# Two-layer transformer block on one core: maxima of the attention stage spread over the slot, and set-up moved out of the delta stage

### What is the reference?

```python
q = q.reshape(bs, seq, NH, HD).transpose(0, 2, 1, 3)
k = jnp.repeat(k, rep, axis=1)
v = jnp.repeat(v, rep, axis=1)
scores = jnp.einsum('bhqd,bhkd->bhqk', q, k) / jnp.sqrt(jnp.float32(HD))
probs = jax.nn.softmax(scores, axis=-1)
out = jnp.einsum('bhqk,bhkd->bhqd', probs, v)
...
ga = (2 * (ga >= 0) - 1) * jnp.maximum(jnp.abs(ga), 0.25)
```

### What does the change do?

In attention a slot's first maximum is issued between the third score and the value products, the second behind the fourth score and the transposes. The maxima are moved in the turn: the last 8 of a unit (`t` from 24) are computed in the first four slots of the next turn. The transposes of the maxima move from slots 9 and 1 to slots 13 and 5, the splitting into parts takes three reductions rather than six, and the DMA of the second half's parts falls in the next turn. In the opening, the delta stage's first weights are loaded and its tiles cleared; the delta stage loses these. The gate's clamp has one instruction fewer, and layer 1's half of it is done by GpSimd in turn 1 of attention.

```diff
+    def load(self, sp, A, loaded):
+
+        src = A["L0_attn_W_qkvz"].rearrange("(k p) n -> p k n", p=P)
+        sp.dma_start(self.w_qkv[:], src[:, :, 0:QKV]).then_inc(loaded, 16)
+        for j in range(2):
+            sp.dma_start(self.taps[j][:].rearrange("p a b -> p (a b)"), A["conv_w"][:, 8 * j:8 * j + 8]).then_inc(loaded, 16)
+        sp.dma_start(self.w_z[:], src[:, :, QKV:QKV + RATIO * P]).then_inc(loaded, 16)
+        sp.dma_start(self.w_out[:, 0].rearrange("p (r n) -> p r n", r=RATIO),
+                     A["L0_attn_W_out"].rearrange("(h r e) n -> e h r n", e=P, r=RATIO)[:, 0]).then_inc(loaded, 16)
+        sp.dma_start(self.norm_w[:], A["norm_w"]).then_inc(loaded, 16)
+
+    def clear(self, pool, sh, cleared):
+
+        for tile in (sh.raw[:, :, :, 0:3], self.r_blk[:], self.r_inv[:], self.z_pair[:], self.state[:], sh.y[:]):
+            pool.memset(tile, 0.0).then_inc(cleared, 1)
+
...
+            sh.delta.load(sp, A, ld_delta)
...
-                dve.tensor_copy(mag[q][:], gate_ps[n][:]).then_inc(sgn, 1)
-                dve.wait_ge(sgn, 4 * n + 2)
-                dve.scalar_tensor_tensor(mag[q][:], mag[q][:], -1.0, mag[q][:], ALU.mult, ALU.max).then_inc(sgn, 1)
-                dve.wait_ge(sgn, 4 * n + 3)
-                dve.tensor_scalar(mag[q][:], mag[q][:], 0.25, None, ALU.max).then_inc(sgn, 1)
-                dve.wait_ge(sgn, 4 * n + 4)
+                dve.tensor_scalar(mag[q][:], gate_ps[n][:], -1.0, 0.25, ALU.mult, ALU.max).then_inc(sgn, 1)
+                dve.wait_ge(sgn, 3 * n + 2)
+                dve.tensor_tensor(mag[q][:], mag[q][:], gate_ps[n][:], ALU.max).then_inc(sgn, 1)
+                dve.wait_ge(sgn, 3 * n + 3)
...
+            dve.wait_ge(ld_masks, 16)
+            sh.delta.identities(dve, sh, ones_in)
+            for n in range(2):
...
+            sh.delta.clear(pool, sh, cleared)
...
+            for n in (2, 3):
+                act.wait_ge(gps, n + 1)
+                act.activation(sh.gate[:].rearrange("p l g b d -> p (l g b d)")[:, n * 512:(n + 1) * 512], gate_ps[n][:], ACT.Copy).then_inc(raw_out, 1)
...
-            weights(0)
-            load_taps(0, 0)
-            load_taps(0, 1)
-            weights_z(0)
-            weights_out(0)
+            sp.sem_inc(ld_wqkv, 16)
+            sp.sem_inc(ld_taps[0], 16)
+            sp.sem_inc(ld_taps[1], 16)
+            sp.sem_inc(ld_wz, 16)
+            sp.sem_inc(ld_wout, 16)
...
-            act.wait_ge(ld_const, 16)
-            act.wait_ge(dve_init, 1)
...
-            dve.memset(raw[:, :, :, 0:3], 0.0)
-            dve.memset(state[:], 0.0)
-            dve.memset(r_blk[:], 0.0)
-            dve.memset(r_inv[:], 0.0)
-            dve.memset(z_pair[:], 0.0)
-            for l in COMPACT:
-                dve.tensor_copy(z_neg[l][:].rearrange("p (m n) -> p m n", m=M), ident.unsqueeze(1).to_broadcast([P, M, P]))
-            for b in range(NB):
-                rows = slice(SB * b, SB * (b + 1))
-                dve.tensor_copy(head_cols(r_first[rows]), ident[rows, rows].unsqueeze(1).to_broadcast([SB, M, SB]))
-            dve.wait_ge(ld_const, 16)
-            dve.tensor_scalar(norm_w[:], norm_w[:], float(P) ** 0.5, None, ALU.mult)
-            dve.memset(y[:], 0.0).then_inc(dve_init, 1)
-            dve.wait_ge(dve_init, 1)
...
+LEAD = 12
 BUF = 3
 RING = 3
 ENTRIES = []
 for slot in range(SLOTS):
     ENTRIES += [("s", slot, h) for h in range(4)]
-    ENTRIES += {1: [("max1",)], 3: [("out1",)], 9: [("max0",)], 11: [("out0",)]}.get(slot, [])
+    ENTRIES += {3: [("out1",)], 5: [("max1",)], 11: [("out0",)], 13: [("max0",)]}.get(slot, [])
 
 
 def attention_phase(nc, A, sh, sem):
...
         def cycle(u):
 
             return u // BUF + 1
+
+        def lead(u, t):
+
+            t += 2 * LEAD
+            return (u - 1, t) if t < 2 * SLOTS else (u, t - 2 * SLOTS)
 
         def ring(u, p, entry):
 
...
                     load_low(u + 1)
                 if u == 1:
                     sh.f1.load(sp, A)
-                if cur:
-                    for h in range(QH):
-                        sp.wait_ge(nmax, (2 * u + h + 1) * 6)
+                for h, v, there in ((1, u - 1, prev), (0, u, cur)):
+                    if there:
+                        sp.wait_ge(nmax, (2 * v + h + 1) * 6)
                         for k in range(PARTS):
-                            sp.dma_start(q_rows[p][DATA + k:DATA + k + 1, h].rearrange("a h (q t) -> a (h q) t", t=P),
-                                         max_part[k][h][:]).then_inc(ld_m[p][h], 16)
+                            sp.dma_start(q_rows[v % BUF][DATA + k:DATA + k + 1, h].rearrange("a h (q t) -> a (h q) t", t=P),
+                                         max_part[k][h][:]).then_inc(ld_m[v % BUF][h], 16)
 
             turns(sp, body)
 
...
                         pool.wait_ge(mm_pv, (u - (BUF - 1)) * SLOTS)
                     pool.tensor_tensor(v_unit[p][:], sh.v_aug[:, bass.ds(b * CH, CH), bass.ds(g, 1), :].rearrange("p c a d -> p (c a) d"),
                                        sh.masks[:, 5 * P:5 * P + 32].unsqueeze(1).to_broadcast([P, KC, 32]), ALU.mult).then_inc(vcp, 1)
+                if u == 1:
+                    sh.f1.gates(pool, sh)
                 if u == 2:
                     sh.f1.fold(pool, sh)
 
...
 
                 def maximum(t):
 
-                    if not cur:
+                    v, t = lead(u, t)
+                    if not 0 <= v < UNITS:
                         return
+                    buf, low = v % BUF, v % 2
+                    if t == 0:
+                        pe.wait_ge(ld_q[buf], 288 * cycle(v))
+                        pe.wait_ge(ld_k[buf], 144 * cycle(v))
+                        if v > 0:
+                            pe.wait_ge(ld_low[low], 24 * 16 * ((v - 1) // 2 + 1))
                     hq, h, qt = t // 16, t // 4 % 4, t % 4
-                    if prev or t >= 2:
-
-                        pe.wait_ge(red, 32 * u + t - 1)
+                    if v > 0 or t >= 2:
+
+                        pe.wait_ge(red, 32 * v + t - 1)
                     cols = slice(qt * P, (qt + 1) * P)
-                    if u == 0:
+                    if v == 0:
                         for hf in range(T // 512):
-                            mm = pe.matmul(m_ps[t % 2][:, hf * 512:(hf + 1) * 512], q_rows[p][0:DATA, hq, h, cols],
-                                           k_rows[p][0:DATA, hf * 512:(hf + 1) * 512], start=True, stop=True)
+                            mm = pe.matmul(m_ps[t % 2][:, hf * 512:(hf + 1) * 512], q_rows[buf][0:DATA, hq, h, cols],
+                                           k_rows[buf][0:DATA, hf * 512:(hf + 1) * 512], start=True, stop=True)
                     else:
-                        pe.matmul(m_ps[t % 2][:, 0:512], q_rows[p][0:64, hq, h, cols], k_rows[p][0:64, 0:512], start=True, stop=True)
-                        mm = pe.matmul(m_ps[t % 2][:, 512:T], q_low[u % 2][64:P, hq, h, cols], k_low[u % 2][64:P, :], start=True, stop=True)
+                        pe.matmul(m_ps[t % 2][:, 0:512], q_rows[buf][0:64, hq, h, cols], k_rows[buf][0:64, 0:512], start=True, stop=True)
+                        mm = pe.matmul(m_ps[t % 2][:, 512:T], q_low[low][64:P, hq, h, cols], k_low[low][64:P, :], start=True, stop=True)
                     mm.then_inc(mm_m, 1)
 
                 def scores(slot, h):
...
                         mm = pe.transpose(ring(u, p, entry)[:, t * P:(t + 1) * P], out_t[hq][:, t * P:(t + 1) * P], ident)
                     mm.then_inc(o_tr, 1)
 
-                if cur:
-                    pe.wait_ge(ld_q[p], 288 * cycle(u))
-                    pe.wait_ge(ld_k[p], 144 * cycle(u))
-                    if u > 0:
-                        pe.wait_ge(ld_low[u % 2], 24 * 16 * ((u - 1) // 2 + 1))
                 if not prev2 and not prev:
                     pe.wait_ge(ld_one, 16 * BUF)
                 for slot in range(SLOTS):
                     for h in range(3):
                         scores(slot, h)
+                    maximum(2 * slot)
                     attend(slot)
                     scores(slot, 3)
 
-                    if slot == 1 and prev:
-                        turn_max(u - 1, 1, ("max1",))
                     if slot == 3 and prev2:
                         turn_out(u - 2, 1, ("out1",))
-                    if slot == 9 and cur:
-                        turn_max(u, 0, ("max0",))
+                    if slot == 5 and prev:
+                        turn_max(u - 1, 1, ("max1",))
                     if slot == 11 and prev:
                         turn_out(u - 1, 0, ("out0",))
-                    maximum(2 * slot)
+                    if slot == 13 and cur:
+                        turn_max(u, 0, ("max0",))
                     maximum(2 * slot + 1)
 
             turns(pe, body)
...
                         dve.tensor_tensor(neg_max[hq][:], neg_max[hq][:], max_part[k - 1][hq][:], ALU.subtract).then_inc(nmax, 1)
 
                 for t in range(2 * SLOTS):
```

(101 more changed lines are left out.)

### What does the profiler show before the change?

How to read it: one execution, slowest core, us unless ns; L and a number is a source line. 1 busy time by engine, 2 the same in 40 slices (tenths; PEclk the granted TensorE clock), 3 DMA queues, 4 the chain that set the end, 5 groups by cost and what they waited for, 6 DMA issues and landing times. The chain is left out here.

```text
span 3989.2 us, 93718 instructions
## 1 busy us (share of the span) xinstructions
PE 3820.2 (96%) x29128; PEld 2114.9 (53%) x29128; DVE 3248.4 (81%) x6996; ACT 3046.6 (76%) x9828; POOL 1036.9 (26%) x1653
## 2 busy tenths in 40 slices
PE   6999999999999999999999999998888999998999
PEld 5566666666666666566666666665712222222555
DVE  6888888888888888888888888887678999994332
ACT  3888888888888888888888888887546878787221
POOL 1233333333333333333333333332303000000221
PEclk8999999999999999999999999999979999999999
DMA  2111110111111111110111101110132122220000
GB/s 87 28 33 32 32 38 22 37 32 32 29 31 38 32 31 28 32 38 27 32 32 32 38 22 38 32 32 24 30 72 51 28 29 36 33 28 1 6 6 11
DMA packets 155745, 126.70 MB, mean 32 GB/s; under 512 B 61841, under 2 KB 131921, under 8 KB 155250
## 3 DMA queue, kind: packets, MB, share of 16 engines
q1 hardware_dynamic: 155634, 125.30, 12.9%
HBM read 83.39 MB, written 6.29 MB: 22 GB/s over the span
## 5 line engine op out<-in xcount | busy, mean ns | idle before, releaser
L2004 ACT ACTIVATE probs<-s_ps 128x512 f32<-128x512 f32 x1024 | 555.4, 600 | 200.0 <-PE s_ps L1936 176.2
L2071 DVE TENSOR_REDUCE row_max<-m_ps 128x1 f32<-128x1024 f32 x512 | 606.9, 1215 | 62.1 <-PE m_ps L1926 55.0
L1292 POOL TENSOR_TENSOR gated<-o,z_silu 128x512 f32<-128x512 f32 x128 | 162.3, 1268 | 1605.3 <-DVE o L1162 1591.8
L1055 DVE SCALAR_TENSOR_TENSOR conv<-raw,taps,conv 128x512 f32<-128x512 f32 x768 | 550.0, 744 | 0.0
L593 PE MATMUL bank<-h_res,w_qkv 128*128 (+1 forms) x1024 | 509.1, 620 | 11.5 <-DMA w_qkv<-in_L_attn_W_qkvz 9.1
L1111 DVE COPY_PREDICATED z_neg<-block_masks_sb,bank 128x512 f32<-128x512 int32 x512 | 373.5, 730 | 147.0 <-PE bank L671 137.1
L932 ACT ACTIVATE r_blk<-bank 32x128 f32<-32x128 f32 x1536 | 405.5, 264 | 13.4
L1936 PE MATMUL s_ps<-raw 75*128 75x512 bf16 x1024 | 316.4, 388 | 12.1 <-DMA raw<-max_part 7.9
L768 PE MATMUL bank<-w_out,o_t 128*128 (+1 forms) x1024 | 277.8, 394 | 0.8 <-ACT o_t L981 0.8
L645 PE MATMUL bank<-w_z,h_in 128*128 128x256 f32 x1024 | 278.1, 394 | 0.0
L1952 PE MATMUL pv_ps<-probs,v_unit 128*32 128x512 f32 x2048 | 275.2, 609 | 1.1 <-ACT probs L2004 0.7
(11 more groups left out here) (293 smaller groups left out, 8673.8 us busy)
## 6 DMA issues: line engine op xcount, KB each, us to landing
h_in<-h_res SPq DMA_DIRECT2D x128, 256.0 KB
decay<-gate_sums SPq DMA_DIRECT2D x128, 256.0 KB, 3.4
raw<-qk_rows SPq DMA_DIRECT2D x288, 32.0 KB
w_qkv<-in_L_attn_W_qkvz SPq DMA_DIRECT2D x16, 512.0 KB
q_low<-qk_rows SPq DMA_DIRECT2D x240, 32.0 KB
w_z<-in_L_attn_W_qkvz SPq DMA_DIRECT2D x16, 256.0 KB
w_out<-in_L_attn_W_out SPq DMA_DIRECT2D x16, 256.0 KB
qk_rows<-qk_parts SPq DMA_DIRECT2D x16, 192.0 KB, 2.4
```

The source lines that it names most:

```text
L1055: dve.scalar_tensor_tensor(conv[j][:, a], src, w, conv[j][:, a], ALU.mult, ALU.add).then_inc(dve_conv, 1)
L2004: act.activation(probs[slot % 2][:, h, :], ring(u, p, ("s", slot, h))[:], ACT.Exp, scale=float(HD) ** -0.5).then_inc(exp, 1)
L2071: dve.tensor_reduce(row_max[hq][:, t % 16:t % 16 + 1], m_ps[t % 2][:], AX.X, ALU.max).then_inc(red, 1)
```

### How long did it take before?

| what | before |
| --- | --- |
| time, median of 3 runs | 3986.51 us (3985.92 to 3988.38) |
| time of the profiled execution | 3991.06 us |
| its span | 3989.2 us |
| TensorE, VectorE, ScalarE, GpSimd busy | 3820.2, 3248.4, 3046.6, 1036.9 us |
| last instruction of the opening on VectorE | 71.00 us |
| first product of the delta stage (L593), and the first copy of it by ScalarE (L856) | 77.50 and 81.71 us |
| first reduction of a maximum, and first score | 2910.48 and 2947.4 us |
| last score of attention | 3670.0 us |
| 3211 to 3255 us: busy of TensorE, VectorE, ScalarE | 43.29, 40.27, 35.03 of 44 us |
| granted TensorE clock there | 1.00 |

### What was predicted before the run?

TensorE was taken to set attention's pace, at 44.5 us a unit. A net loss of 3 to 5 us a unit, fifteen times, 45 to 75 us, against 14 us gained, gave 4035 us, range 3970 to 4080.

### Did it help?

Change in run time: +1.6%.

| | before | changed |
| --- | --- | --- |
| median | 3987.45 us (4 runs, 3985.92 to 3988.98) | 4050.12 us (4 runs, 4042.55 to 4060.15) |
| span of the profiled execution | 3989.2 us | 4047.2 us |
| one attention unit, mean of the same 11 (first and last start of the unit's preparation, divided by 11) | 44.49 us | 49.25 us |
| a plain slot | 2.61 us | 2.72 us |
| VectorE waits for a transposed output, for a transposed maximum (mean, 11 units) | 0.30 us, none | 1.71 us, 1.25 us |

The changed kernel is slower: ratio 1.0161, 95% interval 1.0143 to 1.0178. The two spans differ by 58.0 us, and the traces say where. Attention begins 10.4 us earlier (first preparation of a unit at 2898.88 rather than 2909.27 us), and its first exponential follows it after 30.1 rather than 38.8 us, 8.7 less.

A forecast was written before the change was run, and what follows sets the result against it.

The forecast's parts named there:

- TensorE closes the plain slot: Plain attention slot: TensorE's closed circle of 2.61 us grows to about 2.70 with one more shape switch, 1.4 us a unit.
- VectorE's work on a transpose stays ahead of a reduction that is now ready: Transpose slots: value products queue behind, 1.1 us for each output and 1.4 for each maximum, 5 us a unit.
- Net 3 to 5 us a unit: Attention units: net loss after about 1 us of present waits goes; fifteen times, 45 to 75 us lost.
- The terms as put, 1.4 + 5 - 1: Attention unit: 1.4 us for the extra shape switch, 5 for queueing behind transposes, less about 1 of present waits.
- The earlier start and the set-up give back 14 us: Attention's opening loses eight of unit 0's 32 reductions, 9 us; delta stage's weights and cleared tiles ready before it, 5 us.
- The strongest rival: Attention: early maximum fills TensorE's wait, VectorE alone sets the pace; unit about 41 us, time 3925; chance of faster 0.22.

### Why the prediction came out right, and where it was off

The prediction gave 4035 us, slower; the time is 4050.12 us, 62.7 us over the kernel before. The main cause is the place of the first maximum ahead of the value products: moved alone, in the kernel before, it makes the time 4034.68 us, 48.9 us more, and one attention unit (a turn of 16 slots, each with four scores, value products and two maxima) 47.80 rather than 44.49 us. That this is also the forecast time is chance, since the forecast was for the whole change.

- *TensorE closes the plain slot (one without transposes); a first maximum apart from the second costs one more change of tile shape, to 2.70 us a slot.* It is 2.72 us, 0.11 more than before, 1.8 us a unit where 1.4 was put. In the changed kernel the third score's bank, which ScalarE's fourth exponential gives back, comes free at the same time, and could have set the slot instead. With a sixth change (first maximum between the scores) the way over that bank was shorter and the slot became 2.82 us, which excludes that the bank alone sets it. The Trainium skill, page "TensorEngine Tiling (Array Packing)", Key Properties, says that a change of the tiling mode, not just of the tile, drains TensorE. The trace agrees as far as it shows: 0.32 us to the next product across a change of shape, 0.22 to 0.24 between two maxima.
- *VectorE's work on a transpose stays ahead of a reduction that is now ready, and the value products queue behind it: 5 us a unit.* The mechanism is in the trace: VectorE waits 1.71 us for a transposed output and 1.28 for a maximum, and TensorE's next first maximum waits for the bank. A half unit is eight slots, with one transposed output and one transposed maximum. Its excess over eight plain slots is 24.63 - 8 x 2.72 = 2.9 us, where it was 22.25 - 8 x 2.61 = 1.4 us; with the time that the transposes themselves put ahead of the next maximum taken off (0.44 us for outputs, 0.12 for maxima, in both kernels), the waits are about 2.3 us a half unit, 4.6 a unit, and 1.6 before. In the timeline it is 1.2 us for an output, where 1.1 was put, and 1.2 for a maximum, where 1.4 was put. With the place alone changed these are 1.1 and 0.5 us, 3.2 a unit: the rest of the 4.6 comes with the two parts of a maximum that the changed kernel puts between two reductions.
- *Net 3 to 5 us a unit.* 4.76 us. The terms as put, 1.4 + 5 - 1, made 5.4, and fifteen times that less the 14 us of gains would have been about 4053 us. The likeliest time of 4035 us took less than its own terms, 4.2 us a unit, and lies 15 us low.
- *The earlier start and the set-up give back 14 us: 9 and 5.* In the trace the first exponential comes 8.7 us sooner after the start of attention, and attention starts 10.4 us sooner. Of this second term the moved set-up has 4.1 to 4.6 us, the way saved between the opening's last write and the delta stage's first product and copy, near the 5 put. The rest is not shown to be the change's: four more kernels with the same set-up began attention 2.6 to 7.1 us before 2909.27, and one with the set-up of before 2.8 us before it.
- *Not in the sum: the transposes of the maxima four slots later, and two parts of a maximum between two reductions.* With the place alone put back in the changed kernel, the time was 4009.99 us, not below the kernel before, and a unit 47.03 us: the first score of each half unit waited for the DMA of the maxima's parts. With the maxima of a unit begun and transposed one slot earlier as well, a unit took 45.42 us and the kernel 3996.90. In the changed kernel most of that wait hides behind the stalls of the first maximum (its waits for that DMA are 0.2 us at most in the eleven units). The place alone costs 3.31 us a unit and the rest alone 2.54, 5.85 together, where the changed kernel has 4.76. That is why undoing one part gains less than it seems to cost: VectorE's work put one reduction later gained 20.6 us, not the 47 that its waits had promised.

The strongest rival, that VectorE alone would set the pace, had the unit at 41 us. VectorE's waits grew instead (from 0.27 to 0.36 us in a plain slot, and to 1.71 us at a transpose): it was not the limit of the plain slots, and TensorE, which was, got more changes of tile shape.

### What carries over to other kernels?

Here, giving VectorE its input earlier did not help, as TensorE set the slot and VectorE's program did not take the input in that order. When a product is moved ahead on one engine, look at the older work that its consumer has in front of it: put behind, it gained 20.6 us here. Count the changes of tile shape in a TensorE loop, too: one cost about 0.10 us here, nearly half of the 0.22 us from one product to the next. And before a part of a change is blamed, run it alone and undo it: here 48.9 us alone and 40 us undone, because a second cost was hidden behind the first.

### What did the runs show of the hardware?

A change between the tile shapes of 75 x 128, 64 x 128 and 128 x 32 cost about 0.10 us each, in three kernels with four, five and six of them a slot (maxima together; one ahead of the value products; one between the scores): 2.61, 2.72 and 2.82 us. The three transfers of a maximum's parts, 4 KB each, took 0.59 us apiece to issue and 1.7 us to land (medians), and from the last part to the score that waited for them it was 3.1 and 3.4 us in two timelines (VectorE's work one reduction later, and both maxima behind the fourth score). Three slots between the transpose and that score were not enough for this with the splitting in front; with four, TensorE waited 5 times in 480 us. In turn 1, where the weights of the last stage are loaded, the longest took 11.8 us to land in the changed kernel (14.3 before), and the scores waited for it once in both kernels, 7.9 us before and 9.81 in the changed one. The timeline of the changed kernel:

```profile
2964.96 1.46 PE L1981 MATMUL s_ps<-raw 75*128 75x512 bf16 x3 [9.81 <-DMA raw<-max_part]
```
